# A new table of the order in which each engine takes the stages of sixteen units of tokens

### Which function is being tuned?

```python
x = x + _L0_attn_ref(_layernorm(x, axis=-1), ...)              # sigmoid attention
x = x + _L0_xattn_ref(_layernorm(x, axis=-1), ctx_1024, ctx_1024, ...)  # 16 heads on a context
x = x + _L0_ffn_ref(_layernorm(x, axis=-1), ...)               # shared + 8 experts, silu, all computed
x = x + _L1_attn_ref(_layernorm(x, axis=-1), ...)              # linear attention
x = x + _L1_xattn_ref(_layernorm(x, axis=-1), ctx_1024, ...)
x = x + _L1_ffn_ref(_layernorm(x, axis=-1), ...)               # tree of 256 leaves
x = x + _L2_attn_ref(_layernorm(x, axis=-1), ...)              # linear attention, 8 heads of 64
x = x + _L2_xattn_ref(_layernorm(x, axis=-1), ctx_1024, ctx_1024, ...)
x = x + _L2_ffn_ref(_layernorm(x, axis=-1), ...)               # 8 experts of 64, gelu
x = x + _L3_attn_ref(_layernorm(x, axis=-1), ...)              # low-rank test-time training
x = x + _L3_xattn_ref(_layernorm(x, axis=-1), ctx_1024, ...)
x = x + _L3_ffn_ref(_layernorm(x, axis=-1), ...)               # 2 shared + 4 experts, relu
```

### What was edited?

The strings of ORDER are replaced; nothing else is. The new ones were made by a search that used the durations measured on this kernel and charged a drain of TensorE between matmuls of different strips of rows. Every letter occurs as often as before. The diff, cut to a few lines of each string:

```diff
     "pe": """
-abababcdabaccbaadcababacdbabbadaabcdbcabbdcadccababdcdbdacbaaadadccdabbdbabacbaaaacacacdbabbaabababcbabababababa
-babababababababacabacacbabbdacabadbcbcbcacdcabcbccbacbcdcabcbcabccdcdcdaccabcdbaaddcbacdcbcacdbcacdcdcdcdadcdadc
...
-hhhgfhefhhghehgehhhfhgffgehfhhfhffgeffghhhhfghfhehehhfhgfgefhehgeeeeghfegfeehgeghefgegfehfffehgfgghfhgeghgeghhgg
-ggehghegeeefghhfefefghghhhfhhhfghhfhhfhgggghggfheefefhefhefeefefgheggfhfhfefhhggehhgfefgfeffgfffehfehfghfhgfefgf
-feeffhgefefgfehfhefhgefeghjeehegehgejghjggeehjeegejgeegeejegjghehejegjigjghhhgjgigijgjghgjhihhgihgjghgigjigjhgjh
-igihijkjhjhijhikhjiikhjhjjhhkjikjhhjjikjijhjijkjhjihjjikiikhjkhjjijjlkjjiikilijilikikijiiljiiljikijiliiklijikilk
...
-onppoopoononooponpoopnopnopooonopoponoopopopnpopnpnpnpnpnpnpnpnpnpnpnpnpnnpnpnpnnpnpnpnnpnpnpnpn""",
+abaabcbdababcacabbaabadbbcadacbaabbbcacdaabadcbccbabaaadcdacbabcabababaacaadabababcababdbcbcbcbdbabacadacccaacad
+abbdacaacacadcacacbcdbacacadaabdbadabbccababdcbbbacddacbdabbdcabbcadbabdbabdadbbccdaddabdbdacacbddcbcadbadccbdcb
...
+fhgffghfhffgffehgeefefggfehfegeghhfefhghfghhehfefeghgeggfgfhehgfhggeggfhfhgeghghefgfehhehgfgfeeheheehgefhgfgfgge
+fefeggeefffehffehfegefghggfegfghgehfegfeheeegehegfhgfhfghifgfhhffgihghighghgfghgfifhfghghgifggfhfhggfhghiggfgigh
+gfhgfgiggihghfgifggghihfhihfhhikihfhffhhfhfhhfkhffkfifhfhiffiiffhfkfifhihfhkhfihfhkifkffkfiffkkijiihkhhjikkkijih
+iihikhhikhkikjiiihjikihkijhkikjhihikjikihkhjkjkikkihkhjikhkhiihihjhihjhjhihihikihjkijijkhjhkhkihjihjhjhjhijikhih
...
+ompmpomnpmpnopnnnopnpnonnonopopnopopopopopoponpopnopnpnpopnpnpnpnpnpnpnpopopopopnopopoononononoo""",
     "act": """
-ababaabcbcacdcabdabdadbbcaacdbabcdcabadadaababcbacabadbcbaabababbabdabababacbaabacbcacabcbcdcacbacbaccabbdcccdcd
...
+aababbabcacbacbdcaabdbdacabadbcbaacdacaababababababacdbcbabcabbdcacacdcaacbcbaaccdacadcaabdbcababdacacbdbdddbcbd
...
     "dve": """
-abababaababacbdbacdacadcbaccbabcabdcdbabcdcdbacdaddcbdcbadcadabadbcbaabaadacdabbbabccbcbacbaabababacbccdcaaccaba
...
+ababababaababcbadbacabcbacbcadbacdbcabdcdadccabcdbacdcadadbacdbaaabdbcdaababbbabcbacbccdcacbaccdcaccdcabadaaaddb
...
     "pool": """
-ababccdaabdbcdcdabcadaabbaababcabaccbbbcddaccbdcddacadcdbdbaaadcacbabbbdcbccdceecdddeefdfdfefggfgghhghhffefhefee
...
+ababcdcabadbccadbdcaadaabbaabaabbcbabcccbdacdabdcdcacaabadbcdadbbbdbcdcbeecccdedcecdddffdedgfggfghhegeefheheeeee
...
     "sync": """
-abaacbbdccddfeffgheegghhijiikjjlkkllmommpnooppnn""",
+abaacbbdccddeeegggfffhhhikiijkkjjlllmnmmopppnnoo""",
```

More of the change, by code:

```diff
@@ L73 @@
     "pe": """
-abababcdabaccbaadcababacdbabbadaabcdbcabbdcadccababdcdbdacbaaadadccdabbdbabacbaaaacacacdbabbaabababcbabababababa
-babababababababacabacacbabbdacabadbcbcbcacdcabcbccbacbcdcabcbcabccdcdcdaccabcdbaaddcbacdcbcacdbcacdcdcdcdadcdadc
-dcdcbcdbdadbdadcdcdabdbacabadbcadaadadbabdddadcadbdbdcdadcbdabcabdbcdcbabcbcabbbcbcadbdbaaacbdacabdbaddcccdcdcdc
-bcdccccddcbbcdbbcdbabaacadcddddadaaddddcdadccccdcabdbabbacdabdbabbaadcccbcdadbaaddcabdcababacadabcabaaacabbababa
-abbcabcaabcaadadacabbabdebdbbdcbeedcdbbdbebcbcebcbcdbdecbecdcbdebcebecdcfccecefdcfceecdccefcefcecdcedcfdfcdccded
@@ L79 @@
-fdefefdecdefgfddefefgegededdeefdefgedefefegededfefgfdfgefdegdeggeeddfeffddgffgfefefgfgfedffefegfdfhfgfeffghfhfgf
-efefhfgfhfgfghgfhefeegfhfefhfhgefgeghgfgfhgegghhfgeggfhgfgheghghgfgegfghgheghhfggggehfhgefghghfhgghefgehghghfghf
-hhhgfhefhhghehgehhhfhgffgehfhhfhffgeffghhhhfghfhehehhfhgfgefhehgeeeeghfegfeehgeghefgegfehfffehgfgghfhgeghgeghhgg
-ggehghegeeefghhfefefghghhhfhhhfghhfhhfhgggghggfheefefhefhefeefefgheggfhfhfefhhggehhgfefgfeffgfffehfehfghfhgfefgf
-feeffhgefefgfehfhefhgefeghjeehegehgejghjggeehjeegejgeegeejegjghehejegjigjghhhgjgigijgjghgjhihhgihgjghgigjigjhgjh
@@ L84 @@
-igihijkjhjhijhikhjiikhjhjjhhkjikjhhjjikjijhjijkjhjihjjikiikhjkhjjijjlkjjiikilijilikikijiiljiiljikijiliiklijikilk
[L85 to L92, removed]
-onppoopoononooponpoopnopnopooonopoponoopopopnpopnpnpnpnpnpnpnpnpnpnpnpnpnnpnpnpnnpnpnpnnpnpnpnpn""",
-    "act": """
@@ L105 @@
-opopmnppmpnnppmnpompopmoppomnmpnopnopnmpomppnnoppppoooomooonoppmopmponmmonoppnopnnnponomnpnopommpmnmnpoppnppnopp
-mppnopompomnnpmpomnomnpooppmopmnpnmnnpnpoppooponnoponpnpponpopopnpnnppnpnnpnpnpn""",
-    "dve": """
-abababaababacbdbacdacadcbaccbabcabdcdbabcdcdbacdaddcbdcbadcadabadbcbaabaadacdabbbabccbcbacbaabababacbccdcaaccaba
-addacbadcaaacbbdabdacdaabbabdddabcababcaadacdbabbcbcdbcaadabccbcacababbadbcaaabdbacadcbbcbccddcdbcaabbacabdabcbc
-cbcaabdbacacdddbbdcacbdadcbdddbbcdcdcbdcacdcdcdaccbabddaabbcadcdcabdacacbdadbdbdcdcdadaddccbaacbacaabddbbdabcadc
@@ new lines @@
+abbdacaacacadcacacbcdbacacadaabdbadabbccababdcbbbacddacbdabbdcabbcadbabdbabdadbbccdaddabdbdacacbddcbcadbadccbdcb
+cadabaabcbacadcbdabcaccaacabdcbacabdabcdcdbaddabbbcddbbcbdcadcdabcabdaadbcdadcbdadcdbcbdcbdccabaadbdadcdcbddaaad
+dacbccbcbbcadacdccabcbaccaccadcdabbdbdabcacbaabbdabdaadddabdadaadabadacdbdaacccdabcadcbcdabaabaaaadacbdabccbcebb
+cdcbbcdbdceddebbbbbbcddebcebcbbcbcbbedbedbdbcdcdebdedecbdcbcecdcefeecdccdcccedcedcefcecfdcccdecececfdecddcdeedce
+dedecededededcedcdegefededgdgdeeddfdgdefgdedeegegededgegegededefegffehgeeeggefhehefffgegegfghfeefhfeggggegfeffeh
@@ new lines @@
+feggeggfghggfgeghgegfgegfegfggffefehgfgfegegeegehgeegfggehfgegegehgeghgeghggeffgheeffhgffhgfheffeegeeffgefgeffhg
+fhgffghfhffgffehgeefefggfehfegeghhfefhghfghhehfefeghgeggfgfhehgfhggeggfhfhgeghghefgfehhehgfgfeeheheehgefhgfgfgge
+fefeggeefffehffehfegefghggfegfghgehfegfeheeegehegfhgfhfghifgfhhffgihghighghgfghgfifhfghghgifggfhfhggfhghiggfgigh
+gfhgfgiggihghfgifggghihfhihfhhikihfhffhhfhfhhfkhffkfifhfhiffiiffhfkfifhihfhkhfihfhkifkffkfiffkkijiihkhhjikkkijih
+iihikhhikhkikjiiihjikihkijhkikjhihikjikihkhjkjkikkihkhjikhkhiihihjhihjhjhihihikihjkijijkhjhkhkihjihjhjhjhijikhih
@@ new lines @@
+jhjkijhjijhjijijhjikjkljijiklklkjkjkikiljkkjljikikjlklkikikkiklijikjiliiiljkijkijljkjlkilklijjkiklkjjilklikjjljj
+ljlijllkikiiljijkiiklllljkljkllljllljlkjkjklkllikjkijikiljjkllkklkllkjlikjilkijlijklklilljljjljikljilkjijkjkkljk
+jljikjljijillikiikjkjiklliiliikkikilijlkijljiljijlikjjkliikliiikiiklliikijkjjliiljmkjkkjjklljllklkmkklkjklkljkll
+jlkjkkljkmkljkljmkkmlkjlkjkjjmkkklkmjlljjljmljmlmjljojmjjmjmmojjjjlmloljmjljmljmloljolmjmmjjmlonmlollmomlnmnomom
+lmmmlnmomlmnlolomlnmlnllomlmlmllnmomlnlonmomolmlnomlmonmononmlmollmmonlmnmlnonmoomnmnonmnoonmolonlnmnmnlnlnlnmnm
@@ new lines @@
+nlmonpnmnonnmpnpmnonmonpmnopnomnomponpnomopmnpnponomonmnopomnpnmppnmnmmnpomonnpopommnpnommopoopopmpomnponmpnpmpo
+npopppnppnopompponppmnpooppopopmpopmnmmmnpppmpnompnpppopppnpnppoonnpnmpononpmppnnnnpmpnpnmpopooomnpopomnmnpoopmo
+opnpnoopopnpompnnpmnnompppopmppnnmpopmopomononnopopmnmmpmmppmpmpmnpmpnmnmomomnomomomopopnpmpnomnpmpnpmnopmonmomn
+ompmpomnpmpnopnnnopnpnonnonopopnopopopopopoponpopnopnpnpopnpnpnpnpnpnpnpopopopopnopopoononononoo""",
+    "act": """
+aababbabcacbacbdcaabdbdacabadbcbaacdacaababababababacdbcbabcabbdcacacdcaacbcbaaccdacadcaabdbcababdacacbdbdddbcbd
@@ new lines @@
+ababdaddabcdbdababcacdcdacbbaaaabcabacdadaccbbaabcdcdabcabcbdbdbabbadbdbcadcdacbcabddccabddbaacabdaddbcccadcabcc
+ccabcabaccddbdbbabcabacddabdddadddabdcbaccdbdbccaadcbdcbdbcccdbedbebedecdcbcccbedddddebceccedcdecdedcefdfcefecdf
+edeedeecededdeeeegdgggfdeegeedgeegfegefeefhhgghefgefehefgggffggegehfgfgfgegegfgegfefgefhgffegeegeeheggeeheggeegg
+hffehegfhfegegfgfeefhfefhfghgfefgehegehfehfgfghfhgheheegehgfgefgggfgghfghggfehfheegfghhegffgefgfefggffffheghfggf
+gghfefgehfgfgfhghgfifhihhghifggifffghfghhghigfhfhgihffgfihihhhhhhfhfhfhihkfkhifhifkhfhihikfhkhifikiikhikhihjihkh
@@ new lines @@
+ikjijkjiihkhikjhikhhkkijkikkjhikihhkjhihijikjihjkhikjjiijihjjjkjhjijijjikijllkkljiilkkjilkkjikikiliiiiijkjilkklk
+jjiillkjikjlijljklkliiijllkljkijljklilllkjllkkijkkjkikjlklkiilkijlkjjlklkjliljikjjikjjkjjlijilkjkjlliklijkiklkji
+kjijijlllkjkjlikikklljijljjkjkkllllkmlllkjljljkjjlkmlmmkljljmlkjlljmjlmljmojmlmlolojmllomjmlmollmmmlonlmnmmnomml
+nollnmmlomlnmolomnmnoolmmonoonmlomnnomnomnonnnmnomnlmnmnnonnppmnpomnopmnmnpoompmnnomopnpmonmpmnonpmmpmnmmoomnpnp
+oopmnpppmoppopopopnmpnpmpopmnompnpompnpmnopmpnppoonppmonpnpnnnnnnpmmpompopomnooonpopoopnnoponpnpnmmpppompppomnnm
@@ new lines @@
+pooponpopmnmpmnnoppmnppmoomooompnppnpnpnnmoooopmpopnppnnnopoopnpooponppnpnpopono""",
+    "dve": """
+ababababaababcbadbacabcbacbcadbacdbcabdcdadccabcdbacdcadadbacdbaaabdbcdaababbbabcbacbccdcacbaccdcaccdcabadaaaddb
+daacabaadadabddadaaabdcaabbabdaaabbbcaabbdbaabcbabbdbaabacbaabbbacbaaabbcccdaabbaabcccdacbbbabcacbcaacdbcbcaccbd
+abcaddcdaaccabacdbadbdcabdbdcdbdabdadacdcbdadadbcdaacacacacbcbcacbcbabcadbdadbabccdadabcbabdbacdcaadbabaccbdabdb
+dbdabdadcacddbadcbcbacbcacdbdacbcbadcbaddabcdcbcbcbdbdedbccebeeccdebdcecebdcedbeedcbdcdbcedbcedbddcedccbdcdeddcb
@@ new lines @@
+cdccdcedfcecdcffdfedcdfecedfecddfcdcefedeeddedddecdcedcdgeffggfgdgdgegdgdfgggdegfgedgedfhgehhhghefehefgheegegefh
+egfehfhegfeggeehegfegfgefhhfgeeefgefeegfeeegeeeehgeeeegfehgheeegeegfgheeghgeefhggeghegfgeggefgeeghgefehghehefgfe
+efhgggffeeffghgefefegegfefghffegegfggefgfegfghgegffeefehggfegfegegeheffgegfegghffgfegffgegfgfggefgfgegggffeghgff
```

(18 more changed lines are left out.)

### What did one profiled run look like?

How to read it: one execution, slowest core, us unless ns; L and a number is a source line. 1 busy time by engine, 2 the same in 40 slices (tenths; PEclk the granted TensorE clock), 3 DMA queues, 4 the chain that set the end, 5 groups by cost and what they waited for, 6 DMA issues and landing times.

```text
span 1956.7 us, 41016 instructions
## 1 busy us (share of the span) xinstructions
PE 1826.1 (93%) x16342; PEld 1518.0 (78%) x16342; DVE 1342.6 (69%) x4491; ACT 1041.4 (53%) x2236; POOL 350.1 (18%) x646
## 2 busy tenths in 40 slices
PE   5999998899999998889999999888999999997999
PEld 4698866678888886658888878656888897775888
DVE  6725687867755668886775466897686566788764
ACT  2556663533366774554246676554335767855432
POOL 3101112321101111232200011222221011122220
PEclk8899997989999998899999999998999999998999
DMA  7000000000000000000000000000000000000000
GB/s 294 2 1 1 1 2 2 2 12 12 18 1 7 1 1 1 2 7 7 23 7 7 1 1 1 2 2 7 12 18 7 1 7 1 2 1 1 2 4 9
DMA packets 11280, 23.91 MB, mean 12 GB/s; under 512 B 1232, under 2 KB 9936, under 8 KB 10704
## 3 DMA queue, kind: packets, MB, share of 16 engines
q1 hardware_dynamic: 11088, 21.28, 3.0%
HBM read 19.18 MB, written 2.10 MB: 11 GB/s over the span
## 4 chain that ended last, share of the span: by engine, by line
PE 78%; DVE 15%; ACT 5%; issue 1%; POOL 1%; DMA 0%; SPq 0%; DVEq 0%
PE ps L852 21%; PE ps L842 19%; PE ps L642 2%; PE ps L446 2%; PE ps L1319 2%; PE ps L821 2%; PE ps L1327 2%; PE ps L657 1%; PE ps L649 1%; PE ps L1435 1%; PE ps L1605 1%; PE ps L1444 1%; PE ps L1590 1%; DVE t L1362 1%; PE ps L1598 1%
## 5 line engine op out<-in xcount | busy, mean ns | idle before, releaser
L928 ACT ACTIVATE e<-ps,w_moe 128x256 f32<-128x256 f32 x576 | 237.4, 475 | 150.5 <-PE ps L842 148.1
L852 PE MATMUL ps<-w_moe,e 128*128 128x128 f32 x2304 | 300.6, 276 | 2.4 <-ACT e L928 2.2
L852 PEld LDWEIGHTS ps<-w_moe,e 128*128 128x128 f32 x2304 | 282.0, 191 | 19.3 <-issue 7.5
L417 POOL TENSOR_SCALAR rstd<-mv 128x2 f32<-128x2 f32 x240 | 55.3, 230 | 1291.5 <-DVE mv L409 983.2
L842 PE MATMUL ps<-yT,w_moe 128*128 128x256 f32 x1088 | 274.3, 383 | 0.3 <-DVE x L877 0.3
L877 DVE SCALAR_TENSOR_TENSOR x<-ps,w,x 128x128 f32<-128x128 f32 x384 | 115.4, 344 | 159.9 <-PE ps L852 158.8
L842 PEld LDWEIGHTS ps<-yT,w_moe 128*128 128x128 f32 x1088 | 191.2, 190 | 27.4 <-issue 5.9
L852 PE MATMUL ps<-w_ffn,e 128*128 128x128 f32 x1536 | 202.3, 277 | 0.5 <-DVE e L1838 0.5
L852 PEld LDWEIGHTS ps<-w_ffn,e 128*128 128x128 f32 x1536 | 189.7, 192 | 9.7 <-issue 5.1
L842 PE MATMUL ps<-yT,w_ffn 128*128 128x256 f32 x704 | 179.8, 386 | 0.4 <-DVE x L877 0.4
L419 POOL TENSOR_TENSOR rstd<-rstd,powers 128x2 f32<-128x2 f32 x240 | 175.6, 732 | 20.0
(11 more groups left out here) (360 smaller groups left out, 3617.5 us busy)
## 6 DMA issues: line engine op xcount, KB each, us to landing
w_moe<-w_moe_dram SPq DMA_DIRECT2D x1, 4711.0 KB, 17.4
w_ffn<-w_ffn_dram SPq DMA_DIRECT2D x1, 3152.0 KB, 27.3
ctxv<-ctxv_dram SPq DMA_DIRECT2D x16, 136.0 KB, 2.3
x<-x_dram SPq DMA_DIRECT2D x16, 128.0 KB, 2.3
ctxT<-ctxT_dram SPq DMA_DIRECT2D x16, 128.0 KB, 2.3
out_dram<-x SPq DMA_DIRECT2D x16, 128.0 KB, 1.7
w_lha<-w_lha_dram SPq DMA_DIRECT2D x1, 1088.0 KB, 19.4
w_const<-w_const_dram SPq DMA_DIRECT2D x1, 818.5 KB, 4.4
```

The source lines that it names most:

```text
L417: now = k.pool_step(g.tensor_scalar(sl.rstd[:, at:at + count], sl.mv[:, at:at + count, 1], EPS, None, ALU.add))
L852: last = mm(out, sl.e[:, f * 256 + j * P:f * 256 + (j + 1) * P], w[f"W2_{IN_TURN[name][e]}"][:, f * P:(f + 1) * P], start=(f == 0), stop=( ...
L928: last = a.activation(sl.e[:, f * 256:(f + 1) * 256], sl.ps[:, (e + h) % 2, (f % 2) * 256:(f % 2 + 1) * 256], ACT.Silu, bias=bias_of(w["b1 ...
```

### What were the times without the change?

| | us |
|---|---|
| median of 3 runs | 1953.05 |
| the profiled execution | 1958.55 |
| its span | 1956.7 |
| TensorE (PE) busy | 1826.1 |
| VectorE (DVE) busy | 1342.6 |
| ScalarE (ACT) busy | 1041.4 |
| GpSimd (POOL) busy | 350.1 |
| TensorE's granted clock, mean | 0.964 |

### What was predicted before the run?

TensorE was taken as the bound, busy 1826.1 of 1956.7 us; a quarter of 59.5 us idle plus 29 us clock in four troughs, about 22 us, gave 1931 us, range 1895 to 1965.

### What happened to the run time?

The kernel now needs 1.5% less time.

The kernel after takes 1926.79 us, the median of 4 runs (1926.25 to 1928.57), against 1955.35 us for the kernel before beside it; the ratio is 0.9852, with a 95% interval of 0.9834 to 0.9869. The forecast was 1931 us; the new table is 28.6 us faster, and the interval leaves out 1.

A forecast was written before the change was run, and what follows sets the result against it.

The forecast's parts named there:

- The time lost at half clock: In the four troughs, TensorE's clock of 0.88, 0.91, 0.95 and 0.97 was by itself worth up to 29 us.
- the four deepest troughs: Stretches 300 to 400, 800 to 900, 1200 to 1300 and 1700 to 1800 us, with 59.5 us of TensorE idle.
- The quarter: Share of the troughs' 88.5 us of idle time and clock taken as the gain, about 22 us, an estimate.
- The step that failed: Second group of four units: troughs partly filled, as the third group's units begin sooner, one by one; no separate size.
- What was expected not to move: The start of the kernel: stays as it is, because both tables begin with the first two units.
- The way to the other side: In-order queues: a worse-fitting table makes new waits; troughs' idle time growing by half adds 30 us, 1983 us; slower 0.18.

### Why was the prediction right on the time and wrong on the place?

**The main cause.** The new table is faster because of its coarse order, that is, how far each unit is when others are at their expert networks: with the start of every stage moved at random by up to 0.5 us, which spoils the fit of neighbours in both tables, the new one takes 1997.4 us and the old one 2033.7, 36.3 us apart, where the unspoiled tables are 28.6 apart. Each table was spoiled in one random draw. TensorE is kept busier in troughs in which the units of a group pass their attention layers together while VectorE is at its busiest: in one of the deepest, at 1200 to 1300 us, it is busy 94.5 us of 100 instead of 83.4. Over the span its idle time fell by 21.1 us, from 130.6 to 109.5.

**The time lost at half clock.** The prediction expected idle time and clock to go together, and they did. In the trace before, the granted clock is 0.88 to 0.97 in the stretches where TensorE is least busy and 1.00 where it is full, that is, a mix of its two levels of 1.2 and 2.4 GHz. The time at the lower level fell from 143 to 112 us, and the extra time of matmuls at it by about 15 us. The Trainium skill, TensorE: Matmul & The Clock Gate, What's actually happening, says that the slow level is the default and that activity releases it; the stretches agree.

**The size.** The forecast took a quarter of the 59.5 us of idle time and 29 us of clock in the four deepest troughs, some 15 and 7 us, 22 together; 28.6 were measured, in the traces 20.8 of idle time between matmuls and about 15 of clock, less some 4 us of longer spacing at full clock. The quarter was a guess without a row behind it, and that it came out near is luck: two misses partly cancel in it. More was won than a quarter where the table won at all: between 1000 and 1500 us of the span idle time went from 32.4 to 14.7 us. And two of the four groups won nothing.

**The step that failed** is the place: the prediction said that the new table would fill troughs in the second group of four units, where those of the third begin sooner. The second group is spread widest, its units passing one linear attention layer over 267 us instead of 99, and it won nothing: measured by the TensorE work done, the new table is 11.5 us ahead when it begins and 11.1 when it ends. Its trough was filled, 93.8 us busy of 100 instead of 85.1, and 28 us were won in it; but the expert stretches around it, which the sum of the forecast left at their full share, paid as much: at 500 to 600 us TensorE went from 99.8 of 100 to 96.7, at 600 to 700 from 99.8 to 95.2 and at 900 to 1000 from 99.5 to 93.0. The gain came from the third group, spread over 215 us instead of 104, with 26.6 us, and from the first, spread over 159 us instead of 104, with 11.5 us, which the prediction did not name; the last group, drawn together from 147 to 133 us, lost 5.5. With the new order put into the middle two groups alone the kernel took 1945.0 us against 1956.8, and its trace won 24.6 us there, nearly all in the third group, after 7 us lost at the join of the two tables; with the new order in the first group alone it took 1950.7 us.

So a wider spread does not by itself bring time. What makes the same kind of spread pay in the third group and not in the second was not isolated: no moment was found between them at which the two tables could be joined.

**What was expected not to move** held: at the start, up to 100 us of work, the new table is 1.6 us behind.

**The way to the other side** that the prediction named, new waits because a strict queue fits the chip's durations less well, is real but did not outweigh the gain here. Moving every stage at random by at most 0.5 us shows its price: 70.6 us for the new table.

**The drain** of TensorE at a change of the number of rows that its matmuls use, which the search charged, is not what was won. The new table has 478 changes between matmuls of different numbers of rows, against 441. Two versions of it, with 558 and with 430 such changes, took 1934.0 and 1929.2 us, close to the 1926.8 of the table itself; by these two, whose intervals overlap, a change costs some 0.04 to 0.08 us, which makes the 37 more changes an estimated loss of 1 to 3 us.

### What carries over to other kernels?

Where independent units share in-order engines, look for stretches in which the limiting engine idles beside a busy second one, and judge a new order by the work done at equal times rather than by how deep one trough is: a trough that is filled from a stretch that was full brings nothing. Keep two qualities of an order apart: the progress of the units carries the difference between these tables (29 us, and 36 with the fit of neighbours spoiled), while the fit of neighbouring stages is worth 70 us and more to either, and is lost by moves of half a microsecond. To test which of them a change is made of, spoil the other in both versions alike.

### What did the runs show of the hardware that was not expected?

A change of rows adds some 93 ns to the spacing of matmuls, whatever their length: 112 ns become 204 after 128 columns of data, 216 become 309 after 256, and 431 become 522 after 512. The same 205 and 309 ns stand where the rows stay at 128 and only the columns of the array in use go from 128 to 64. Between 128 and 80 rows nothing is added: the spacing is 112 ns one way and 110 the other.

The whole spacing at a change, idle time taken off, is no measure of its price. Between the versions with 430 and with 558 changes of rows the spacings at them grow from 99.3 to 135.2 us, 0.28 us for each of the 128 more; but the spacings at the other changes of stage, of which there are 128 fewer, fall from 346.2 to 314.8 us. The profiled span grows by 10.0 us, 0.08 us each, and the median by 4.8.

ScalarE loads its tables more often under the new order, and the kernel is faster all the same. The costliest row of its loads, of the kernel before and then of the kernel after:

```profile
L928 ACT ACT_TABLE_LOAD x63 | 80.8, 1283 | 1.1
```

```profile
L928 ACT ACT_TABLE_LOAD x77 | 98.8, 1283 | 1.4
```

That is 18 us more on an engine busy 55% of the span, beside a span that is 32 us shorter.
